# Two attention and FFN layers on eight cores: FFN and query weights split by GpSimd inside the first attention loop, and another order of projections and DRAM trips in the opening

## The edit

- Opening: the last chunk of the context is loaded, split and multiplied after the query weights and the query projection. The parts of the queries, then those of the keys, are written to DRAM ahead of all twelve gathers. TensorE waits for the gathers only after the first spare piece, the first shift and half of the second spare piece, and ScalarE no longer waits for them.
- The output weights `wo0` are loaded after the gathers and split wholly by GpSimd, behind the second spare piece; `wv1` is split two spares later.
- The router, A, B and `wq1` weights are loaded during the loop of the first attention. GpSimd splits them there: the router weights at once, the rest in 20 pieces of 128x512, two behind each spare piece from the third on. Each piece takes three GpSimd instructions. `routed_ffn` has no loads and no weight splits left.
- The first attention's buffers are laid into those of later stages (`lent`).

```diff
@@ -152,20 +162,24 @@
...
-        wq, wk, wv = (sb(n, [P, 2, DC, w], F16) for n, w in (("wqT", L.DO), ("wkT", L.KV), ("wvT", L.KV)))
+        flats, smalls = lent(wo_raw), lent(ffn.raw)
+        wq = flats(2 * DC * L.DO).rearrange("p (s c n) -> p s c n", s=2, c=DC)
+        wk, wv = (smalls(2 * DC * L.KV).rearrange("p (s c n) -> p s c n", s=2, c=DC) for _ in range(2))
...
-        q_flat = sb("q_flat", [P, 2, L.NQ, QL], F16)
-        k_flat = sb("k_flat", [P, 2, CTX], F16)
+        q_flat = flats(2 * L.NQ * QL).rearrange("p (s m n) -> p s m n", s=2, m=L.NQ)
+        k_flat = flats(2 * CTX).rearrange("p (s n) -> p s n", s=2)
...
-        aT = sb("aT", [P, 2, CO, QL], F16)
...
+        aT_raw = sb("aT", [P, 2 * CO * QL], F16)
+        aT = aT_raw[:, :].rearrange("p (s c q) -> p s c q", s=2, c=CO)
+        piece_in = aT_raw[:, :].bitcast(F32).rearrange("p (b n) -> p b n", b=2)
...
@@ -205,10 +219,15 @@
...
+        s_piece, s_split, s_keys = [sem(f"piece_in{n}") for n in range(2)], sem("piece_split"), sem("ffn_keys_in")
...
+        later = [(a["wq1"][c * P:(c + 1) * P, n:n + D], [wq1[:, s, c, n:n + D] for s in range(2)], L1.sq)
+                 for c in range(DC) for n in range(0, wq1.shape[3], D)]
+        later += [(a["wA"][c * P:(c + 1) * P, :], [ffn.wa[:, s, c, :] for s in range(2)], ffn.SW) for c in range(DC)]
+        later += [(a["wB"][c * P:(c + 1) * P, :], [ffn.wb[:, s, c, :] for s in range(2)], ffn.SW) for c in range(ffn.NBC)]
...
@@ -218,28 +237,31 @@
...
             for c in range(1, DC):
+                if c == DC - 1:
+                    sp.dma_start(wq_in, by_chunk(a["wq0"])).then_inc(s_wq, 16)
                 sp.dma_start(ctx_in[:, c, :], a["ctxT"][c * P:(c + 1) * P, :]).then_inc(s_ctx[c], 16)
-            sp.dma_start(wq_in, by_chunk(a["wq0"])).then_inc(s_wq, 16)
             sp.dma_start(wv_in, by_chunk(a["wv0"])).then_inc(s_wv, 16)
...
             sp.dma_start(w1_view, by_chunk(a["wk1"])).then_inc(s_w1, 16)
-            sp.dma_start(wo_in, by_chunk(a["wo0"])).then_inc(s_wo, 16)
-            for flat, dram, tile, parts, done, lo, n in (
-                    (k_flat[:, :, :], k_dram, k_tile, KPARTS, s_kd, s_klo, NC),
-                    (q_flat[:, :, :, :].rearrange("p s m q -> p s (m q)"), q_dram, q_tile, QPARTS, s_qd, s_qlo, 2)):
+            moved = ((q_flat[:, :, :, :].rearrange("p s m q -> p s (m q)"), q_dram, q_tile, QPARTS, s_qd, s_qlo, 2),
+                     (k_flat[:, :, :], k_dram, k_tile, KPARTS, s_kd, s_klo, NC))
+            for flat, dram, tile, parts, done, lo, n in moved:
                 sp.wait_ge(lo, n)
...
                     sp.dma_start(dram[part], flat[:, part, :]).then_inc(done, 16)
+            for flat, dram, tile, parts, done, lo, n in moved:
                 sp.wait_ge(done, 32)
...
                                      ).then_inc(s_kq, 16)
+            sp.wait_ge(s_kq, 2 * NKQ)
+            sp.dma_start(wo_in, by_chunk(a["wo0"])).then_inc(s_wo, 16)
             sp.wait_ge(s_plo, 2)
...
@@ -247,6 +269,11 @@
...
+            sp.dma_start(ffn.wr_in[:, :, :], by_chunk(a["wR"])).then_inc(s_keys, 16)
+            sp.dma_start(ffn.keys[:, :], a["keysT"]).then_inc(s_keys, 16)
+            for k, (src, _, _) in enumerate(later):
+                wait(sp, s_split, k - 1)
+                sp.dma_start(piece_in[:, k % 2, :], src).then_inc(s_piece[k % 2], 16)
...
@@ -276,22 +303,30 @@
...
-            def both(n, scale):
-                pool.wait_ge(s_w1, 16 * (n + 1))
-                settled(pool.tensor_scalar(wkv1[n][:, 0, :, :], w1_view, scale, 0.0, ALU.mult, ALU.add))
-                settled(pool.tensor_scalar(w1_view, w1_view, scale, 0.0, ALU.mult, ALU.add))
-                pool.tensor_tensor(wkv1[n][:, 1, :, :], w1_view, wkv1[n][:, 0, :, :], ALU.subtract).then_inc(s_plo, 1)
+            def both(loaded, n, dst, src, scale):
+                pool.wait_ge(loaded, 16 * n)
+                settled(pool.tensor_scalar(dst[:, 0, :, :], src, scale, 0.0, ALU.mult, ALU.add))
+                settled(pool.tensor_scalar(src, src, scale, 0.0, ALU.mult, ALU.add))
+                pool.tensor_tensor(dst[:, 1, :, :], src, dst[:, 0, :, :], ALU.subtract).then_inc(s_plo, 1)
...
-            both(0, L1.sk)
-            lower(DC + 4, woT, wo_in, L.so)
-            both(1, L1.sv)
+            both(s_w1, 1, wkv1[0], w1_view, L1.sk)
...
-            pool.wait_ge(s_plo, 4)
+            def scaled(src, dst, scale):
+                settled(pool.tensor_scalar(dst[0], src, scale, 0.0, ALU.mult, ALU.add))
+                settled(pool.tensor_scalar(src, src, scale, 0.0, ALU.mult, ALU.add))
+                return pool.tensor_tensor(dst[1], src, dst[0], ALU.subtract)
+            def piece(k):
+                pool.wait_ge(s_piece[k % 2], 16 * (k // 2 + 1))
+                scaled(piece_in[:, k % 2, :], *later[k][1:]).then_inc(s_split, 1)
+                pool.wait_ge(s_split, k + 1)
+            pool.wait_ge(s_plo, 2)
...
@@ -310,7 +345,23 @@
...
+                if f == FIRST - 1:
+                    pool.wait_ge(s_kq, 2 * NKQ)
+                    pool.wait_ge(s_red, FILLS)
+                    pool.wait_ge(s_vc, len(VCH))
+                    pool.wait_ge(s_keys, 32)
+                    settled(scaled(ffn.wr_in[:, :, :], [ffn.wr[:, s, :, :] for s in range(2)], ffn.SW))
+                if f == FIRST:
+                    both(s_wo, 1, woT, wo_in, L.so)
+                    pool.wait_ge(s_plo, 3)
+                if f == FIRST + 2:
+                    both(s_w1, 2, wkv1[1], w1_view, L1.sv)
+                    pool.wait_ge(s_plo, 4)
+                if f >= FIRST:
+                    for k in range((f - FIRST) * PER, min((f - FIRST + 1) * PER, len(later))):
+                        piece(k)
...
+            pool.wait_ge(s_split, len(later))
...
@@ -330,17 +381,17 @@
...
+                if c == DC - 1:
+                    high(wq[:, 0, :, :], wq_in, L.sq, s_wq)
...
-            high(wq[:, 0, :, :], wq_in, L.sq, s_wq)
-            for n, (a0, ln) in enumerate(KCH):
-                act.wait_ge(s_k, n + 1)
-                act.activation(k_flat[:, 0, a0:a0 + ln], psum[:, KB[n], 0:ln], ACT.Copy, scale=1.0 / L.sk).then_inc(s_khi, 1)
-            high(wv[:, 0, :, :], wv_in, L.sv, s_wv)
...
-            high(woT[:, 0, :, :], wo_in, L.so, s_wo)
+            high(wv[:, 0, :, :], wv_in, L.sv, s_wv)
+            for n, (a0, ln) in enumerate(KCH):
+                act.wait_ge(s_k, n + 1)
+                act.activation(k_flat[:, 0, a0:a0 + ln], psum[:, KB[n], 0:ln], ACT.Copy, scale=1.0 / L.sk).then_inc(s_khi, 1)
...
@@ -380,7 +431,6 @@
...
-            act.wait_ge(s_kq, 2 * NKQ)
...
@@ -540,16 +591,19 @@
...
-            pe.wait_ge(s_lo, 1)
-            for c in range(DC):
-                pe.wait_ge(s_lo, 2 + c)
+            def keys(c):
...
-            pe.wait_ge(s_lo, DC + 2)
+            pe.wait_ge(s_lo, 1)
+            for c in range(DC - 1):
+                pe.wait_ge(s_lo, 2 + c)
+                keys(c)
+            pe.wait_ge(s_lo, 1 + DC)
...
@@ -558,6 +612,8 @@
...
+            pe.wait_ge(s_lo, 2 + DC)
+            keys(DC - 1)
...
@@ -677,18 +733,19 @@
...
             pe.wait_ge(s_qhi, 2)
-            pe.wait_ge(s_plo, 1)
             for k, turn in enumerate(opening[:FILLS]):
...
                 take_turn(turn)
+                if k == 0:
+                    pe.wait_ge(s_plo, 1)
                 values(len(v_ops) * k // FILLS, len(v_ops) * (k + 1) // FILLS)
-            pe.wait_ge(s_ones, 32)
-            pe.wait_ge(s_kq, 2 * NKQ)
             pe.wait_ge(s_vc, len(VCH))
...
             spare_ops(1, 0, len(OPS) // 2, ("F", 0, 0))
+            pe.wait_ge(s_ones, 32)
+            pe.wait_ge(s_kq, 2 * NKQ)
             for turn in opening[FILLS + 1:]:
...
@@ -738,27 +795,35 @@
...
-def routed_ffn(nc, x_sb, ident32, wA, wB, wR, keysT, wQ, wq1, late, scale1, tag):
...
+class RoutedWeights:
...
+    def __init__(self, nc, stack):
+        sb = lambda name, shape, dt: stack.enter_context(nc.sbuf_tensor(f"f0_{name}", shape, dt))
...
+        n = 2 * DC * self.NB
+        self.wa = self.raw[:, 0:n].rearrange("p (s c n) -> p s c n", s=2, c=DC)
+        self.wb = self.raw[:, n:n + 2 * self.NBC * D].rearrange("p (s c n) -> p s c n", s=2, c=self.NBC)
...
+def routed_ffn(nc, x_sb, ident32, w, late, tag):
...
@@ -778,64 +843,29 @@
...
-        wq1_in = sb("wq1_in", [P, DC, wq1.shape[3]], F32)
...
-        pairs = ((wr32, wr), (wa32, wa), (wb32, wb))
-        halves = slice(0, DC // 2), slice(DC // 2, DC)
...
-        @block.sync
-        def _(sp):
-            for n, (dst, src) in enumerate(((wr32, wR), (wa32, wA), (wb32, wB))):
...
-            for c in range(DC):
-                sp.dma_start(wq1_in[:, c, :], wQ[c * P:(c + 1) * P, :]).then_inc(s_wq1[c], 16)
-        @block.gpsimd
-        def _(pool):
-            for c in range(DC - 1):
-                pool.wait_ge(s_wq1[c], 16)
```

(100 more changed lines are left out.)

## The program it belongs to

```python
# x: (4, 256, 512) f32, ctx: (4, 1601, 512) f32
x = x + attention_0(layernorm(x), ctx)   # 32 heads of 16, 8 KV heads; rms norm with ln_w, then wq, wk, wv, softmax, wo
x = x + routed_ffn(layernorm(x))
x = x + attention_1(layernorm(x), ctx)   # 16 heads of 96, 4 KV heads, keys = ctx and the latents
x = x + int8_ffn(x)                      # 8-bit quantised Wg, Wu, Wd (1376 wide)

def routed_ffn(x):                       # 64 experts of rank 8, top 16
    q = jnp.einsum('bsd,rd->bsr', x, Wq_w)            # router, 16 wide
    scores = jnp.einsum('bsr,er->bse', q, keys)
    top_vals, top_idx = jax.lax.top_k(scores, 16)
    top_w = softmax(top_vals)
    gate = sum(one_hot(top_idx, 64) * top_w)
    z = jnp.einsum('bsd,nd->bsn', x, A_w)             # 512 wide
    z_gated = z.reshape(..., 64, 8) * gate
    return jnp.einsum('bsn,on->bso', z_gated, B_w) * 2.0
```

## Where the time went without the edit

| | |
|---|---|
| time, median of 3 runs | 461.09 us (459.56 to 476.43) |
| profiled execution, its own time | 459.83 us |
| span of its slowest core (the one shown) | 458.0 us |
| spans of the eight cores | 447.5 to 458.0 us, granted clock 0.950 to 0.973 |
| PE (TensorE) busy in the span | 387.4 us, 85% |
| DVE (VectorE) | 323.2 us, 71% |
| ACT (ScalarE) | 259.6 us, 57% |
| POOL (GpSimd) | 171.4 us, 37% |

### One profiled run, no edit

The page is one execution under the profiler, slowest core; times in us unless marked ns, Lnnn a source line. Parts: engine busy times, 40 slices in busy tenths (PEclk is TensorE's granted clock), DMA queues, the critical chain, the costliest instruction groups (busy, mean ns, idle before and its releaser), DMA issues. The chain is left out here.

```text
span 458.0 us, 7378 instructions; the slowest of 8 cores (447.5 to 458.0 us)
## 1 busy us (share of the span) xinstructions
PE 387.4 (85%) x2958; PEld 182.5 (40%) x2958; DVE 323.2 (71%) x473; ACT 259.6 (57%) x382; POOL 171.4 (37%) x154
## 2 busy tenths in 40 slices
PE   0679579999999999999996968979899989987764
PEld 0346332232333333333353436734445545542323
DVE  5957648988898788860155864978869898993354
ACT  3433226877777676777643414355687875972232
POOL 9138071211301232211303960025565765787020
PEclk9989889999999999999997999998999998998878
DMA  8977710000000000000049113001213121544000
GB/s 164 294 261 106 151 50 1 3 1 1 2 1 0 1 2 1 1 2 1 0 85 337 42 50 137 2 0 29 79 55 126 67 93 53 196 133 176 1 0 24
DMA packets 13958, 31.27 MB, mean 68 GB/s; under 512 B 1539, under 2 KB 3869, under 8 KB 13917
## 3 DMA queue, kind: packets, MB, share of 16 engines
q1 hardware_dynamic: 13923, 30.79, 23.4%
HBM read 29.17 MB, written 1.62 MB: 67 GB/s over the span
## 5 line engine op out<-in xcount | busy, mean ns | idle before, releaser
L474 DVE TENSOR_REDUCE a_mpart<-a_ps 128x2 f32<-128x1024 f32 x96 | 113.6, 1221 | 16.5 <-PE a_ps L592 15.2
L392 ACT ACTIVATE a_p<-a_ps 128x1024 f32<-128x1024 f32 (+1 forms) x104 | 104.7, 1022 | 35.6 <-PE a_ps L619 33.9
L1288 POOL TENSOR_TENSOR a_p<-a_p 128x512 f16<-128x512 f32 (+1 forms) x60 | 78.2, 1317 | 70.7 <-ACT a_p L1372 70.3
L633 PE MATMUL a_ps<-a_p,a_v 128*32 128x256 f32 (+1 forms) x832 | 66.2, 391 | 0.2 <-ACT a_p L392 0.2
L1595 PE MATMUL a_ps<-a_p,a_v 128*97 128x512 f16 (+1 forms) x180 | 51.1, 393 | 3.0 <-POOL a_p L1288 3.0
L1581 PE MATMUL a_ps<-a_q,a_k 98*128 98x512 f16 (+1 forms) x180 | 50.1, 388 | 0.8 <-ACT a_q L1352 0.8
L1426 DVE TENSOR_REDUCE a_mpart<-a_ps 128x1 f32<-128x512 f32 (+1 forms) x64 | 39.3, 637 | 15.7 <-PE a_ps L1552 15.0
L1371 ACT ACTIVATE a_p<-a_ps 128x512 f32<-128x512 f32 (+1 forms) x60 | 36.4, 607 | 20.7 <-PE a_ps L1595 19.4
L302 POOL TENSOR_SCALAR a_last_in<-a_pair_in 32x401 f32<-32x401 f32 (+1 forms) x12 | 6.3, 524 | 97.4 <-ACT a_pair_in L373 97.4
L619 PE MATMUL a_ps<-a_q,a_k 64*128 64x512 f16 (+1 forms) x208 | 40.7, 388 | 1.3 <-DVE a_mpart L474 1.0
L592 PE MATMUL a_ps<-a_k,a_q 64*128 64x512 f16 (+1 forms) x224 | 33.8, 334 | 5.9 <-ACT a_p L392 3.3
(11 more groups left out here) (239 smaller groups left out, 577.8 us busy)
## 6 DMA issues: line engine op xcount, KB each, us to landing
a_k<-in_ctxT SPq DMA_DIRECT2D x4, 800.5 KB, 14.6
f_wq_in<-in_wq SPq DMA_DIRECT2D x4, 768.0 KB, 12.8
a_stage<-in_wo SPq DMA_DIRECT2D x4, 768.0 KB, 6.0
f_raw<-in_Wd SPq DMA_DIRECT2D x4, 688.0 KB, 5.2
f_raw<-in_Wg SPq DMA_DIRECT2D x5, 512.0 KB, 3.5
f_raw<-in_Wu SPq DMA_DIRECT2D x5, 512.0 KB, 4.3
a_k<-a_k_parts SPq DMA_DIRECT2D x6, 200.1 KB, 7.4
a_v<-in_wq SPq DMA_DIRECT2D x1, 1024.0 KB, 21.2
```

The source lines that it names most:

```text
L392: act.activation(p_buf[0:n, e % NP, :, :], psum[0:n, bank:bank + 2, :], ACT.Exp, scale=float(HD) ** -0.5).then_inc(s_exp, 1)
L474: ins = dve.tensor_reduce(parts[:, :, m], psum[:, bank:bank + 2, 0:ln], AX, ALU.max)
L633: ins = pe.matmul(oT[row:row + VW, :], v_all[0:n, t, s * NG + g, :], p_buf[0:n, e % NP, s, r * QL:(r + 1) * QL], start=t == 0, stop=t == T ...
L1288: pool.tensor_tensor(p16[0:n, buf, 1, :], p32[0:n, buf, :], p16[0:n, buf, 0, :], ALU.subtract).then_inc(s_plo, 1)
```

## Forecast, written ahead of the run

The loop's middle was taken as bound by TensorE (60.9 of 63 us busy), the routed FFN block's end as set by GpSimd. From 461 us, minus 6 (opening), minus 8 (FFN), plus 2 (loop): 449 us, range 442 to 456.

## Timing with the edit

Change in run time: -3.9%.

The changed kernel takes 443.22 us (median of 4 executions, 440.65 to 447.51), the kernel before 460.59 us beside it. The ratio is 0.9611, 95% interval 0.9523 to 0.97: faster by 3 to 4.8%, inside the range, 6 us under the forecast of 449. The ratio leaves out one execution of each kernel (476.43 and 447.51 us) that ran in the chip's slower state.

The account below looks back on a forecast made before the run.

Parts of the forecast that it names:

- the 8 forecast: Routed FFN: the keys' wait, the split of B before the gating and GpSimd's late end all go; gain 8 us.
- the wait for the router's keys: Routed FFN: the product with the router's keys waits 3.44 us for their load; this wait goes.
- the split of B ahead of the gating: Routed FFN: the gating of z stands 3.45 us behind the split of B, until 258.9 us; this goes.
- a residual sum done 5.9 us earlier: Routed FFN: TensorE's chain of value pieces, z, transposes and y remains; residual sum near 262.8 instead of 268.7 us.
- GpSimd's late end: Routed FFN's end: GpSimd's last wq1 split ends at 271.1 us, 2.4 us after x_sb; that goes too.
- The opening: Writes first, gathers landed at about 52 us; spare piece follows without gap, score blocks start near 57 us: 6 us gained.
- The price in the loop: First attention's loop: GpSimd has room for the added splits, but stretches VectorE's work, whose maxima score blocks await; costs 2 us.
- The way to the other side: Loop: GpSimd over one spare behind, ScalarE waits, maxima stretched; twelve 2 us stalls give 471 us; slower by over 2%: 0.04.

## Review

### Why the prediction was right, and where its terms were off

The direction and the range held, 443.22 us against a forecast of 449. The forecast was 6 us too slow: both gains were larger than their terms (10 and 6.7 us instead of 8 and 6), and the loop lost 1.2 us instead of 2. Two of the three reasons given were wrong, the one for the opening and the one for the loop.

- **Main cause of the outcome: the routed FFN no longer loads or splits weights, 37.7 to 27.65 us (median of the cores), 10 us against the 8 forecast.** The forecast added the wait for the router's keys (3.4 us) and the split of B ahead of the gating into a residual sum done 5.9 us earlier, and GpSimd's late end (2.4 us).
  - The end was right. On the slowest core the next block started 2.7 us behind the residual sum, with GpSimd ending it, and now 0.3.
  - The residual sum came 7.5 us earlier into the block on the slowest cores, not 5.9, and its parts were others. The timelines of these two cores give them. First, VectorE gets the router's scores 3.5 us earlier, since nothing waits for the loads of A and of the keys; these had been queued when the block began, 2 MB of A and B with 3 MB of query weights behind them. Second, the split work that is gone is worth 2 us: brought back alone, on data that needed no load and with no query weights to split, it made the block 31.3 us, of which 1.7 us came from the fill of the test data, which held up a VectorE operation. Third, three VectorE operations ahead of the gating are no longer stretched beside GpSimd's split of the query weights. They took 1.38, 2.52 and 3.45 us; with the same splits of A and B and GpSimd idle they took 0.29, 0.29 and 2.29. Of these 4.5 us some 3.3 counted, as the gating then has to wait for z. Against this, TensorE had made up 1.4 us behind the gating.
  - None of the parts is worth much by itself. With the keys alone loaded first, the kernel before gained nothing (ratio 1.0027, interval 0.999 to 1.0064): the residual sum was done 2.5 us earlier (median of the cores), but GpSimd still ended the block, as it could begin on the query weights, loaded behind A and B, only 15.1 us in (slowest core) and ended 38.2 us in. With only the query weights brought back into the block of the changed kernel, it took 29.1 us: GpSimd began 6.9 us in and no longer ended the block, and VectorE's gate was stretched to 2.51 us again, but now had room. So 2 us of the 10 are the split work and 1.5 us the query weights, each alone. The other 6.5 us arise only where both stand together with their loads; how these divide is read from the timelines, and no run brought back the loads of A and B alone.
- **The opening: 6 us forecast, 6.7 us measured, by another mechanism than the one given, so that the size fitted by luck.** The forecast had the gathers landed at 52 us because both writes go first. They landed at 55.7 us as median of the cores, against 56.8 (54.6 to 55.7 in the four kernels with the new order). What paid was the second half of the edit: the first spare piece, the shift and half of the second spare piece now run before TensorE waits. Moving only the waits in the kernel before brought the score blocks from 62.65 to 57.1 us and the time from 460.92 to 455.28 us; putting only the waits back in the changed kernel left 60.65 us. The wait itself remains on most cores, up to 4.35 us on core 1. The spare piece also became cheaper, 2.22 instead of 3.6 to 4.2 us: the clock granted to it on the slowest core was 0.57 before and is 1.00 after.
- **The price in the loop: 2 us forecast for VectorE slowed by a busy GpSimd; that cost is not there.** GpSimd's busy time in 63 us of the loop went from 11.8 to 43.6 us, and with each piece's subtraction done twice to 55.7 us; VectorE's maxima stayed at 1222 and 1221 ns and the kernel at 443.3 us. They read PSUM, and are reductions. The loop did grow by 1.2 us as median, but by the granted clock. In the kernel before with only the waits moved, and nothing added to GpSimd, it grew by 1.0 us too. In the changed kernel the six cores on which TensorE waits for the gathers just before the loop take 170.8 to 173.1 us for it (core 1, granted 0.63 for the next 12.5 us: 172.1); the two cores that hardly waited take 170.6, and with the waits put ahead of the spare piece all eight take 170.7. The Trainium skill, page "SBUF — State Buffer", section "Who interferes with whom", says that on this chip a `tensor_reduce` never contends with GpSimd, while a `tensor_scalar` can, and an operation with two SBUF inputs does against a GpSimd operation that reads SBUF. The traces agree on each: 1222 and 1221 ns for the reductions, 398 against 466 ns for the small `tensor_scalar` of the loop, and 0.29 against 2.51 us for the gate (two SBUF inputs) when GpSimd splits the query weights beside it.
- **The way to the other side**, ScalarE held up by a GpSimd that falls behind, did not occur: ScalarE waited for no GpSimd operation in the loop, even with the pieces made half as long again.
- **The rest**: the slowest core gained a further 2.2 us behind the FFN (186.6 to 184.4 us), of which 1.7 in the first 12 us, where the granted clock is 1.00 instead of 0.86. As median of the cores it is 0.6 us. The remaining difference between the cores' medians (16.4 us) and the measured time (17.4 us) may come from which core is the slowest in an execution; no run shows it.

### What to carry to other kernels

When a block waits for several loads that were issued together, look for what stands at the end of the queue and which engine ends the block: the wait that the profile shows at one product (the keys, 3.4 us) can be worth nothing by itself. A small VectorE operation that is stretched beside GpSimd costs only where VectorE has no room: the same stretched gate (2.5 us) held up the block when the splits of A and B stood around it, and hardly without them. If a DRAM round trip can't be made shorter, put work that doesn't need it in front of the wait: that gave 4.7 to 5.5 of the 6.7 us here, and kept TensorE's clock up for that work (granted 1.00 instead of 0.57). Elementwise work moved to GpSimd was free here beside VectorE's reductions from PSUM, and dear beside small operations on SBUF.

### What the runs showed of the hardware

- A 4 KB load of the keys took 10.3 us to land behind 2 MB of weights in the kernel before, and 2.0 us in the changed one, where it stands behind one load of 32 KB that itself landed in 1.9 us. The Trainium skill, page "DMA: Bandwidth & Descriptors", section "Queues, rings and completion order", says that each engine takes the descriptors of a ring in their order; both numbers agree. Of the kernel before and of the changed one, DMA issues with KB each and us to landing:

```profile
f_keys<-in_keysT SPq DMA_DIRECT2D x1, 4.0 KB, 10.3
```

```profile
f_keys<-in_keysT SPq DMA_DIRECT2D x1, 4.0 KB, 2.0
```

- A VectorE operation on SBUF can be held until a GpSimd operation ends, whatever its own size: 0.17 us became 1.83 (two columns, beside a fill), 0.29 us became 3.00 (`f_diff`, two SBUF inputs, beside a subtraction of 3.10 us that ended 0.15 us before it). In the kernel before the same happened to the gate's operations, up to 3.02 us for one of 0.29. Timeline of the kernel with the query weights back in the FFN:

```profile
238.00 3.10 POOL L865 TENSOR_TENSOR a_wo<-f_wq_in,a_wo 128x1536 f16<-128x1536 f32 x1
238.25 3.00 DVE L922 TENSOR_TENSOR f_diff<-f_sc,f_top 128x128 f32<-128x128 f32 x1
```
